# Graph network on one core: GpSimd stores all rows of the first convolution, ScalarE scales one-hots and clears beside the maxima, and node loads run beside their use

### Which function is being tuned?

```python
def _kgconv(x, src, dst, e, W, b, ai_w, ai_b, aj_w, aj_b, ew_w, ew_b):
    x = x @ W.T + b
    x_i, x_j = x[dst], x[src]
    alpha = x_i @ ai_w.T + ai_b + (x_j @ aj_w.T + aj_b) + (e @ ew_w.T + ew_b)
    alpha = leaky_relu(alpha, 0.01)
    m = segment_max(alpha, src)
    ex = exp(alpha - m[src])
    alpha = ex / (segment_sum(ex, src)[src] + 1e-16)
    return relu(segment_sum(alpha * (x_j + e), dst))      # e = r @ rel_w.T + rel_b
...
h = relu(layernorm(x))
x = x + conv2(relu(conv1(h)))
h = relu(layernorm(x))
edge = concat(h[dst], h[src] - h[dst])
return x + segment_max(relu(edge @ W1 + b1) @ W2 + b2, dst)
```

### What does the change do?

- POOL now stores all 101 batches of the first convolution (`KEPT_EARLY` is -1 there), and ScalarE none.
- ScalarE clears `row_starts` during the search for leaders (the first half of each batch) and the tile maxima of the first convolution (the second half), paced by TensorE's products; its stores in the second convolution no longer clear.
- In the first convolution's peaks, ScalarE makes the scaled block one-hots `hot_big`; VectorE still does in the second.
- In the messages, VectorE's order is turned: the carry of a batch, the next batch's vector products, the scan of the batch, the next batch's attribute products.
- Node loads stand in the same block as the work on them, with a counter for each group of seven; the last stage works and stores group by group.

```diff
@@ -53,9 +53,8 @@
...
-KEPT_EARLY = (TURNS * 3 // 4, TURNS * 16 // 25)
-EXP_AFTER = (TURNS * 16 // 25, TURNS * 11 // 25)
-assert TURNS - KEPT_EARLY[0] <= EXP_AFTER[1]
+KEPT_EARLY = (-1, TURNS * 16 // 25)
+EXP_AFTER = (0, TURNS * 11 // 25)
...
@@ -605,55 +604,30 @@
...
-                    if b > early * RING + 1:
+                    if b > max(early * RING + 1, 0):
                         store_late(b - 1)
...
                 act.dma_start(wide[:, bass.ds(b * BT, BT), :], got[:, r]).then_inc(kept[r], 16)
-                if clear is not None:
-                    for half in range(2):
-                        act.dma_start(blank[:, bass.ds((b + clear) * BT + half * HB, HB), :],
-                                      zero[:, :].rearrange("p (t f) -> p t f", f=D)).then_inc(cleared, 16)
-
-            if clear and begin == 0:
-                act.wait_ge(gathered[0], 16 * BT)
-                act.dma_start(wide[:, 0:BT, :], got[:, 0]).then_inc(kept[0], 16)
...
@@ -762,6 +736,18 @@
...
+                if half is not None:
+                    @block.scalar
+                    def _(act):
+                        blank = row_starts.rearrange("(p t) f -> p t f", p=P)
+
+                        def clear(b, r, turn):
+                            act.wait_ge(pairs, b * 2 + (2 * RING + 2))
+                            act.dma_start(blank[:, bass.ds(b * BT + half * HB, HB), :],
+                                          zero[:, :].rearrange("p (t f) -> p t f", f=D)).then_inc(cleared, 16)
+
+                        over_batches(act, clear)
...
@@ -882,6 +869,15 @@
...
+                if fresh:
+                    @block.scalar
+                    def _(act):
+                        def scaled(b, r, turn):
+                            act.wait_ge(hot_ready, b + 1)
+                            act.activation(hot_big[:, r % 2], hot_blk[r % 2][:, :, :], ACT.Copy, scale=BIG).then_inc(big_ready, 1)
+
+                        over_batches(act, scaled)
...
@@ -905,7 +901,8 @@
...
                         dve.wait_ge(hot_ready, b + 1)
-                        dve.tensor_scalar(hot_big[:, k], hot_blk[k][:, :, :], BIG, None, ALU.mult).then_inc(val_ready, 1)
+                        if not fresh:
+                            dve.tensor_scalar(hot_big[:, k], hot_blk[k][:, :, :], BIG, None, ALU.mult).then_inc(big_ready, 1)
                         value_columns(dve, hot_val[:, k], hot_blk[k][:, :, :], spread, b, since).then_inc(val_ready, 1)
...
@@ -944,7 +941,8 @@
...
-                        pe.wait_ge(val_ready, b * 2 + 2)
+                        pe.wait_ge(big_ready, b + 1)
+                        pe.wait_ge(val_ready, b + 1)
...
@@ -1382,19 +1382,25 @@
...
-                    def batch(b, r, turn, since):
-                        k = r % 2
+                    def vectors(b, r, turn, since):
                         dve.wait_ge(loaded[r], 32 * turn)
                         dve.wait_ge(scanned, b + 2)
...
+                        dve.tensor_tensor(msg[:, r % 2, 0:D + 1].rearrange("p f t -> p t f"), back[:, r, :, 0:D + 1],
+                                          bcast(share[:, bass.ds(b * BT - since * BT, BT)], [P, BT, D + 1]),
+                                          ALU.mult).then_inc(msg_ready, 1)
+
+                    def attributes(b, r, since):
+                        dve.tensor_tensor(msg[:, r % 2, D + 1:M].rearrange("p f t -> p t f"), att[:, r],
+                                          bcast(share[:, bass.ds(b * BT - since * BT, BT)], [P, BT, R]),
+                                          ALU.mult).then_inc(msg_ready, 1)
+
+                    def carry(b, k):
                         dve.wait_ge(msg_ready, b * 2 + 2)
                         dve.wait_ge(scanned, b + 3)
                         dve.scalar_tensor_tensor(msg[:, k, :, 0], run[:, 1 - k, :, BT - 1], cont[:, bass.ds(b * BT, 1)],
                                                  msg[:, k, :, 0], ALU.mult, ALU.add).then_inc(carried, 1)
+
+                    def prefix(b, k):
...
@@ -1406,27 +1412,34 @@
...
-                    batch(0, 0, 1, 0)
+                    vectors(0, 0, 1, 0)
+                    attributes(0, 0, 0)
                     for nth, low in enumerate(range(0, TURNS, 2 * RING)):
                         high = min(low + 2 * RING, TURNS)
+                        dve.wait_ge(msg_ready, 2 * (low * RING + 1))
                         shares(low * RING + 1, high * RING + 1, nth + 2)
                         with dve.Fori(low, high) as i:
                             for u in range(1, RING + 1):
-                                batch(i * RING + u, u % RING, i + (u // RING + 1), low * RING + 1)
+                                b, since = i * RING + u, low * RING + 1
+                                carry(i * RING + (u - 1), (u - 1) % 2)
+                                vectors(b, u % RING, i + (u // RING + 1), since)
+                                prefix(i * RING + (u - 1), (u - 1) % 2)
+                                attributes(b, u % RING, since)
+                    carry(NBATCH - 1, (NBATCH - 1) % 2)
+                    prefix(NBATCH - 1, (NBATCH - 1) % 2)
...
+        def node_rows(block, source, dest, fetched):
+
+            @block.gpsimd
+            def _(pool):
+                for b in range(NB):
+                    pool.indirect_dma_start(dest[:, b], None, source, bass.IndirectOffsetOnAxis(
+                        ap=end_i[:, b:b + 1], axis=0)).then_inc(fetched[b // 7], 16)
+                for j in range(NB // 7):
+                    pool.wait_ge(fetched[j], 16 * 7)
...
@@ -1435,9 +1448,11 @@
...
-                node_rows(tag, rows, agg)
+                fetched = [lasting(f"r_fe{tag}{j}") for j in range(NB // 7)]
                 turned, copied, e_ready, added = (sem(f"c_{n}{tag}") for n in ("tu", "co", "e", "ad"))
                 with nc.Block() as block:
+                    node_rows(block, rows, agg, fetched)
+
...
@@ -1453,6 +1468,7 @@
...
                                 pe.wait_ge(copied, j)
+                            pe.wait_ge(fetched[j], 16 * 7)
...
@@ -1757,23 +1773,30 @@
...
-            node_rows("m", peak_rows, agg)
...
+                    for j in range(NB // 7):
+                        part = slice(7 * j, 7 * j + 7)
+                        dve.wait_ge(fetched[j], 16 * 7)
+                        then(dve.tensor_tensor(agg[:, part, :], agg[:, part, :], mid(b2_sb[:, :], [P, 7, D]), ALU.add))
+                        then(dve.tensor_tensor(agg[:, part, :], agg[:, part, :], bcast(has[:, part], [P, 7, D]), ALU.mult))
+                        dve.tensor_tensor(agg[:, part, :], agg[:, part, :], x_sb[:, part, :], ALU.add).then_inc(done, 1)
...
+                    for j in range(NB // 7):
+                        sp.wait_ge(done, j + 1)
+                        high = min(7 * j + 7, full)
+                        sp.dma_start(out[7 * j * P:high * P, :].rearrange("(b p) f -> p b f", p=P), agg[:, 7 * j:high]).then_inc(stored, 16)
                     sp.dma_start(out[full * P:N, :], agg[0:N - full * P, full]).then_inc(stored, 16)
-                    sp.wait_ge(stored, 32)
+                    sp.wait_ge(stored, 16 * (NB // 7 + 1))
...
```

More of the change, by code:

```diff
@@ L586, in late_count @@
         def late_count(b, early):
-            return b // RING - early + (1 if b % RING else 0)
+            return b // RING + 1 if early < 0 else b // RING - early + (1 if b % RING else 0)
         def fetch(block, got, tabled, gathered, kept, kept_late, early, first, firsts):
@@ L607, in _ @@
                     r = b % RING
-                    if b - RING <= early * RING:
+                    if b < RING and early < 0:
+                        pass
+                    elif b - RING <= early * RING:
                         pool.wait_ge(kept[r], 16 * (b // RING) + 16)
@@ L618, in _, with keep @@
                     store_late(NBATCH - 1)
-        def keep(act, got, gathered, kept, begin, end, clear):
+        def keep(act, got, gathered, kept, begin, end):
             wide = flow.rearrange("(p t) f -> p t f", p=P)
-            blank = row_starts.rearrange("(p t) f -> p t f", p=P)
             def store(b, r, turn):
@@ L628, in store @@
                 act.dma_start(wide[:, bass.ds(b * BT, BT), :], got[:, r]).then_inc(kept[r], 16)
-                if clear is not None:
-                    for half in range(2):
-                        act.dma_start(blank[:, bass.ds((b + clear) * BT + half * HB, HB), :],
-                                      zero[:, :].rearrange("p (t f) -> p t f", f=D)).then_inc(cleared, 16)
-            if clear and begin == 0:
-                act.wait_ge(gathered[0], 16 * BT)
-                act.dma_start(wide[:, 0:BT, :], got[:, 0]).then_inc(kept[0], 16)
[L637 to L656, removed]
+            over_batches(act, store, begin, end)
         def expand(block, over, n, tag, zk, first, firsts, scattered):
@@ L734, in _, with tile_maxima @@
```

(39 more changed lines are left out.)

### What does the profiler show before the change?

One profiled execution on the slowest core, in us unless ns is written; L12 is line 12 of the kernel. 1 busy time (PEld: TensorE's weight loads), 2 busy tenths in 40 slices (PEclk: granted clock), 3 DMA queues, 4 the chain that ended last, 5 costly groups with the idle time before them and its releaser, 6 DMA issues. The chain is left out here.

```text
span 7773.7 us, 151479 instructions
## 1 busy us (share of the span) xinstructions
PE 3649.7 (47%) x48110; PEld 2987.9 (38%) x48110; DVE 5641.1 (73%) x9242; ACT 1130.2 (15%) x1269; POOL 5068.3 (65%) x5224
## 2 busy tenths in 40 slices
PE   7967977766563000596755563000333333333331
PEld 7845656666463000465655453000222222222221
DVE  2868999999899995399999899995134444444442
ACT  0000000000003774000000003774011111111110
POOL 0057777788777402577776777776277777777775
PEclk9999976677887555558899896555555555555555
DMA  5034455788888974247765888995123333333332
GB/s 194 0 60 125 132 176 196 246 291 274 288 280 282 316 276 165 49 132 222 224 182 157 273 281 280 329 327 197 28 74 79 78 79 79 79 79 79 79 79 53
DMA packets 627958, 1324.58 MB, mean 170 GB/s; under 512 B 181951, under 2 KB 286949, under 8 KB 624667
## 3 DMA queue, kind: packets, MB, share of 16 engines
q1 hardware_dynamic: 342938, 910.93, 35.3%
q0 software_dynamic: 174048, 205.59, 13.3%
q10 hardware_dynamic: 110880, 207.04, 7.3%
HBM read 822.14 MB, written 500.89 MB: 170 GB/s over the span
## 5 line engine op out<-in xcount | busy, mean ns | idle before, releaser
L613 POOL DMA_INDIRECT got<-table,src_i x3232 | 3214.0, 994 | 1021.6 <-issue 984.8
L1621 POOL DMA_INDIRECT e_got<-b_table,e_index x1616 | 1525.3, 944 | 499.9 <-issue 400.8
L1658 DVE TENSOR_TENSOR e_pre<-e_a,e_got 128x256 f32<-128x256 f32 x404 | 172.7, 427 | 1098.0 <-DMA e_got<-b_table,e_index 1079.7
L1704 PE MATMUL e_tp<-ident,e_pre 128*128 128x128 f32 x808 | 277.4, 447 | 1143.1 <-DVE e_pre L1658 1143.1
L1075 PE MATMUL fp<-pp,x_t 128*128 128x98 bf16 x9696 | 540.0, 222 | 338.2 <-DVE x_t L1032 171.4
L1401 DVE TENSOR_TENSOR_SCAN s_run<-s_same,msg 128x1552 f32<-128x1552 bf16 x202 | 684.1, 3387 | 7.0
L1365 ACT ACTIVATE acc<-s_run 128x1552 f32<-128x1552 f32 x202 | 602.6, 2983 | 349.8 <-DVE s_run L1401 327.6
L1075 PEld LDWEIGHTS fp<-pp,x_t 128*128 128x128 bf16 x9696 | 508.5, 106 | 369.6 <-issue 193.4
L1704 PEld LDWEIGHTS e_tp<-ident,e_pre 128*128 128x128 f32 x808 | 117.0, 204 | 1217.7 <-issue 654.2
L1256 PE MATMUL segps<-ident,last 128*97 128x128 f32 x2 | 1.0, 501 | 1237.4 <-PEq L137 1237.4
L1713 PE MATMUL e_mp<-w_sb,e_hid 64*128 64x64 f32 x3232 | 452.5, 430 | 222.2 <-ACT e_hid L1730 161.7
(11 more groups left out here) (268 smaller groups left out, 7852.1 us busy)
## 6 DMA issues: line engine op xcount, KB each, us to landing
rows<-acc SPq DMA_DIRECT2D x202, 776.0 KB, 3.9
s_back<-flow SPq DMA_DIRECT2D x202, 528.0 KB
u_lo<-edge_hots SPq DMA_DIRECT2D x202, 512.0 KB
x_ti<-lane_hots SPq DMA_DIRECT2D x202, 512.0 KB
flow<-got ACTq DMA_DIRECT2D x138, 528.0 KB
got<-table,src_i POOLq DMA_INDIRECT x3232
row_starts<-zero ACTq DMA_DIRECT2D x202, 256.0 KB
edge_hots<-g_lo SPq DMA_DIRECT2D x101, 512.0 KB
```

The costliest lines, as they stand in the source:

```text
L613: pool.indirect_dma_start(got[:, r, t], None, table, bass.IndirectOffsetOnAxis(ap=src_i[:, b * BT + t:b * BT + t + 1], axis=0)).then_inc(g ...
L1621: pool.indirect_dma_start(got[:, u, t], None, b_table, bass.IndirectOffsetOnAxis(ap=index[:, u, t:t + 1], axis=0)).then_inc(gathered[u], 16)
```

### How fast was the old version?

| | us |
|---|---|
| median of 3 runs | 7781.74 (7779.99 to 7786.81) |
| the profiled execution's own time | 7775.78 |
| its span in the profile | 7773.7 |
| VectorE (DVE) busy | 5641.1 (73%) |
| POOL busy | 5068.3 (65%) |
| TensorE (PE) busy | 3649.7 (47%) |
| ScalarE (ACT) busy | 1130.2 (15%) |

### Faster or slower?

Run time went down by 1.8%.

The changed kernel takes 7639.05 us (median of 4 runs, 7637.13 to 7647.53) against 7781.57 us beside it: a ratio of 0.9818, 95% interval 0.9801 to 0.9835, or 142.5 us less. It was forecast at 7660 us, 7630 to 7705. The profiled execution has a span of 7645.7 us, 128.0 us under that of before; the difference of the medians is larger, because the profiled execution of before was 5.8 us under its median (7775.78 us) and this one 8.5 us above it (7647.53 us).

The account below looks back on a forecast made before the run. The prediction took each part to act in a stage with its own limit. It summed 70 (node loads) + 13 (kernel's end) + 25 (scaling) + 14 (messages) = 122 us, giving 7660 us, range 7630 to 7705.

Parts of the forecast that it names:

- Node loads: Both convolutions and kernel's end: group work runs under the loads, 35 us twice, so 70 us, and 13 us at the end.
- Scaling of one-hots: First convolution's peaks: VectorE fills the stage; its scalings are worth about 33 us, taken as 25 as TensorE may become limit.
- Messages of the first convolution: VectorE bounds them; carry and scan no longer stand back to back, 0.12 us a batch: 12 us gained.
- Messages of the second convolution: Vectors there already wait for data, as POOL is still gathering: only 2 us gained.
- Stores on POOL cost nothing: 73 more POOL stores of about 0.6 us; gathers still finish hundreds of microseconds before the first convolution's last message.
- Clears beside the maxima fit: Two maxima stages: 26 MB more each, about 110 GB/s, should still fit beside a DMA share of 0.45.
- The way to a slower kernel that was named: Clears crowd the digit loads, two maxima stages stretch by a third, 160 us, kernel takes 7820 us; slower 0.04.

### Why was the prediction right, and where its steps missed?

The kernel was forecast to fall by 122 us to 7660 us and fell by 142.5 us to 7639.05 us (ratio 0.9818, 0.9801 to 0.9835). The time is in the range of 7630 to 7705 us, near its low end. Part of that is luck: two terms were too small by 13 and 9 us, and two others were too large by 1.5 and 7.5 us, one of them with the wrong sign.

The main cause is the overlap of the node loads with the work on them. With the three loads put back ahead of that work, and nothing else undone, the kernel took 7736.40 us, 97 us of the 142.5. Scaling on ScalarE is the second: with it alone undone the kernel took 7675.63 us, 37 us more. The order of the messages is the third: 7646.36 us with it alone undone, 7 us more. The three add up to 141 us. These runs were made beside the kernel of before at 7778.59 us, 3 us lower than in the main result; by the ratios the three are 100, 38 and 11 us, and each ratio has an interval of some 13 us either way.

- **Node loads: the mechanism right, the size small.** The forecast was that the work on seven groups of node rows would slide under the loads: 35 us for each convolution and 13 us for the last stage. The stages lost 39.7, 38.6 and 17.7 us, 96 us in place of 83. In the first convolution the time from the last load's issue to the last operation went from 48.9 to 9.2 us. Of that, the groups behind the loads fell from 41.9 to 6.6 us, which alone is the 35 us; the 7.1 us between the last issue and the first group's turn on TensorE fell to 2.6 us, and this barrier was named in the forecast without any us of its own. In the last stage the output is now stored by groups as well: from VectorE's last operation to the end it takes 4.0 us in place of 10.4, for which the forecast had no term.
- **Scaling of one-hots: the limit right, the size small.** The forecast worked out 33 us and then took 25, because TensorE might become the limit of the stage; that step failed. The stage lost 34.1 us (464.3 to 430.2). TensorE was busy for 345 of 420 us at a mean granted clock of 0.66, between its two levels of 1.2 and 2.4 GHz, and VectorE for 412. In these peaks VectorE waited only 1.3 us for TensorE's sums, and 2.7 us before. A busy share beside a mean clock does not tell whether an engine is the limit; the waits for it do.
- **Messages of the first convolution: right.** 12 us were forecast, from carry and scan no longer standing back to back, and the stage went from 588.8 to 578.3 us; with the old order alone put back it took 589.2 us. The carry still waits 0.22 us for the products right before it, but a batch now takes 5.66 us and not 5.76, as no dependent pair but that one stands back to back.
- **Messages of the second convolution: the step that failed, with the wrong sign.** 2 us of gain were forecast; the stage got longer, from 607.5 to 613.0 us, and with the old order alone put back it was 607.7 us. Four other kernels with the new order took 609.3 to 612.1 us, so the loss is 2 to 5 us. The forecast saw that the vector products wait for the gathers there, and not what the new order does in front of such a wait: the scan of the batch before stands behind it. So 3 us more lie between POOL's last store and the end (20.9 us against 17.9); the rest varies between executions. When ScalarE stored four more batches ahead of the exponential, so that POOL no longer stood still for 40.8 us, the same stage took 579.2 us and the kernel 7617.11 us (ratio 0.9785): the gathers had set its end.
- **Stores on POOL cost nothing: right, with one thing unseen.** The reason given was that POOL still ends its gathers far ahead of the last message; it issued the last one of the first convolution at 2689 us (2651 us before), and the messages end at 2978 us. With stores, clears and scaling all as before, the kernel took 7683.97 us (ratio 0.9868), and with the scaling alone as before 7675.63 us (0.9867). What the forecast did not see is that these stores must not stand behind the scaling. ScalarE works through its program in order; with the stores put back there behind the scaling, POOL stood still for 844 us, VectorE waited 827.5 us for the exponential, and the kernel took 8465.81 us. The Trainium skill says in "Trainium Architecture — The Big Picture", section "Inside one NeuronCore", that each engine has its own instruction stream and that engines meet only through semaphores. The trace of that run agrees: POOL sat idle for those 844 us for a store that was not yet reached in another engine's stream.
- **Clears beside the maxima fit: right, and less was added than forecast.** The DMA share went from 0.45 to 0.67 in the leaders and from 0.50 to 0.71 in the tile maxima, and both stages kept their length to about 1 us. The traffic rose by 81 and 82 GB/s (120 to 201, 133 to 215) and not by 110, as 22 and 24 clears already lay in these windows before, beside the stores, where 101 stand now. The way to a slower kernel that was named, stages stretched by a third, did not come.

What stays open: the changed kernel's profiled execution ran 8.5 us above its median, and differences of some 5 us in stages that the diff leaves alone, such as the edge network, are not explained further.

### What carries over to other kernels?

Here a load of many parts in a block of its own, with one counter, left the whole of the work behind it exposed (42 us); a counter for each group hid all but the last group (6.6 us), as the loads of a group take 8.75 us and its work 5.9 us. The price is a few semaphores. Before work is moved to an engine that looks idle, read what else stands behind it in that engine's program: an engine that is 15% busy can still hold back the store for which another waits, here POOL for 844 us. And an order that hides a dependency may put finished work behind a wait for data, which costs where the data come last (3 us here).

### What was not expected of the hardware?

Most gathers that POOL issues while VectorE makes the lane one-hots (`x_t`) in the first convolution's first lookup take 1.8 us in place of 0.95. Timelines of POOL and of VectorE in the changed kernel:

```profile
1501.09 0.95 POOL L614 DMA_INDIRECT got<-table,src_i  x1 [0.30 <-issue]
1502.34 1.78 POOL L614 DMA_INDIRECT got<-table,src_i  x1 [0.30 <-issue]
1504.43 0.95 POOL L614 DMA_INDIRECT got<-table,src_i  x1 [0.30 <-issue]
```

```profile
1502.08 0.75 DVE L1030 TENSOR_SCALAR x_t<-x_los,lane 128x2048 bf16<-128x2048 bf16 x1
...
1506.74 0.75 DVE L1030 TENSOR_SCALAR x_t<-x_los,lane 128x2048 bf16<-128x2048 bf16 x1
```

In 79 of the 101 batches a gather begins inside `x_t`, and it takes 1.76 to 1.86 us. In 13 more it begins 0.4 to 0.5 us ahead of `x_t`, takes 1.24 to 1.35 us and ends some 0.1 us behind it. Over the window from 1450 to 1905 us a gather takes 1.20 us in the mean (352.8 us for 294), against 0.95 us in the peaks (308.0 us for 324). The second convolution can serve as a comparison: in its lookup VectorE does the same operations without `x_t`, which comes by DMA. There, from 3800 to 4190 us, no gather takes more than 1.21 us, and the mean is 1.02 us (282.8 us for 276). One of the longest:

```profile
3902.95 1.19 POOL L614 DMA_INDIRECT got<-table,src_i  x1 [0.30 <-issue]
```

The Trainium skill says in "SBUF — State Buffer", section "SBUF: two separate sides", that VectorE and GpSimd share one pair of ports as an exclusive lock: whichever starts first, GpSimd or a VectorE operation in a mode that uses both ports, holds the pair for its whole instruction. The rows agree with that in time and direction. That `x_t` ran in such a mode is not shown, no run here changed it, and why a gather without `x_t` still takes up to 1.21 us in this stage stays open.
